# Moving the last stage of an attention kernel into the program block of its heads

### What does this kernel compute?

```python
scores = einsum('bhqd,bhkd->bhqk', Q, K) * D ** -0.5        # 16 heads of D = 64, 4 groups of K and V
scores = scores + rel_pos_bias[:, clip(|q - k|)]
out = einsum('bhqk,bhkd->bhqd', softmax(where(mask, scores, -1e9)), V)
x = x + out.reshape(1024, 16 * 64) @ Wo                     # the output projection
h = layernorm(x) @ weight @ aux_weight1 @ aux_weight2
x = x + tanh(h + bias)
```

### What was edited?

`finish` goes away as a block of its own. Its instructions for each engine stand at the end of that engine's program in the block of `attend`, ordered by the semaphores of `attend`. The transposes use the three PSUM banks of the search (`a_ps`) as a ring where they had four; `acc` and the product of the weights use `s_ps`, the feed-forward product uses `o_ps`, and the SBUF buffers are pieces of `words`. TensorE waits for `s_norm` before every block, and the normalising of block 7 moves behind VectorE's third copy. The product of two weights (`w_ps`) comes ahead of the first transpose. The rest of the layernorm, feed-forward and store is the same text with other buffers.

```diff
-        attend(nc, ins, scr, v_scale, keys, seeking, stores, ending, attn, den)
-        banks.close()
-        finish(nc, ending, attn, den, out)
+        attend(nc, ins, scr, v_scale, keys, seeking, stores, ending, attn, den, out)
...
+        acc, z = s_ps[:, 0:2, :], o_ps
+        w_ps = s_ps[:, 2, 0:2 * P].rearrange("p (i n) -> p i n", n=P)
...
+        def ring(k):
+            return seeking.a_ps[:, k % A_BUFS, :]
+
+        def finish_on_tensor(pe):
+            for bank_read, count in ((s_exp, HEADS * STEPS), (s_copy, HEADS * FAR_PER_HEAD), (s_near, HEADS * NEAR_PER_HEAD),
+                                     (s_max, 2 * HEADS)):
+                pe.wait_ge(bank_read, count)
+            pe.wait_ge(s_in, 80)
+            pe.matmul(w_ps[:, 0, :], w[:, 1, :], w[:, 2, :], start=True, stop=True).then_inc(s_w, 1)
+            for e in range(NE + 1):
+                if e < NE:
+                    pe.wait_ge(s_norm, e + 1)
+                    for half in range(2):
+                        if half == 0 and e >= 2:
+                            pe.wait_ge(s_ev2, e - 1)
+                        if half == 1 and e >= 1:
+                            pe.wait_ge(s_ev, e)
+                        for q in range(4):
+                            mm = pe.transpose(ring(2 * e + half)[:, q * P:(q + 1) * P],
+                                              attn[:, half * 4 + q, e * P:(e + 1) * P], ident[:, :])
+                        mm.then_inc(s_tr, 1)
...
+        def finish_on_vector(dve):
+            for e in range(NE):
+                dve.wait_ge(s_tr, 2 * e + 1)
+                if e >= 2:
+                    dve.wait_ge(s_acc, 2 * (e - 1))
+                dve.tensor_copy(attnT[:, e % 2, 0:512], ring(2 * e)).then_inc(s_ev, 1)
+                if e == 2:
+                    dve.wait_ge(s_osum, 4 * HEADS + 1)
+                    dve.reciprocal(den[:, :, HEADS - 2:HEADS], den[:, :, HEADS - 2:HEADS]).then_inc(s_recip, 1)
+                    dve.wait_ge(s_recip, 2)
+                    normalise(dve, attn, den, NE - 1, s_norm)
...
@@ @block.tensor of attend
             for s in range(LAG):
                 scores(0, s, 1)
             through_heads(slot)
+            finish_on_tensor(pe)
...
-def finish(nc, ending, attn, den, out):
...
-        @block.tensor
-        def _(pe):
-            pe.wait_ge(s_in, 80)
-            for e in range(NE + 1):
-                if e < NE:
-                    if e == NE - 1:
-                        pe.wait_ge(s_norm, 1)
-                    for half in range(2):
-                        if e >= 2:
-                            pe.wait_ge(s_ev if half == 0 else s_ev2, e - 1)
-                        for q in range(4):
-                            mm = pe.transpose(tr[:, (2 * e + half) % 4, q * P:(q + 1) * P],
-                                              attn[:, half * 4 + q, e * P:(e + 1) * P], ident[:, :])
-                        mm.then_inc(s_tr, 1)
-                if e == 0:
-                    pe.matmul(w_ps[:, 0, :], w[:, 1, :], w[:, 2, :], start=True, stop=True).then_inc(s_w, 1)
...
-        @block.vector
-        def _(dve):
-            dve.reciprocal(den[:, :, HEADS - 2:HEADS], den[:, :, HEADS - 2:HEADS]).then_inc(s_den, 1)
-            dve.wait_ge(s_den, 1)
-            normalise(dve, attn, den, NE - 1, s_norm)
```

More of the change, by code:

```diff
@@ L227, in attention @@
         keys = Keys(nc, outer)
-        banks = outer.enter_context(ExitStack())
-        seeking = Seeking(nc, outer, banks)
+        seeking = Seeking(nc, outer)
         stores = Stores(nc, outer)
@@ L285, with __init__ @@
 class Seeking:
-    def __init__(self, nc, ctx, banks):
+    def __init__(self, nc, ctx):
         def sb(name, shape, dt):
@@ L301, in __init__ @@
         self.top = sb("top", [P, 2, BLOCKS], F32)
-        self.a_ps = banks.enter_context(nc.psum_tensor("a_ps", [P, A_BUFS, 512], F32))
+        self.a_ps = ctx.enter_context(nc.psum_tensor("a_ps", [P, A_BUFS, 512], F32))
         words = sb("words", [P, 9344], F32)
+        self.words = words
         self.tab_k = words[:, 0:4096].rearrange("p (c i n) -> p c i n", c=TABLES, i=2)
@@ L1082, in _, with attend @@
             mm.then_inc(s_ones, 1)
-def attend(nc, ins, scr, v_scale, keys, seeking, stores, ending, attn, den):
+def attend(nc, ins, scr, v_scale, keys, seeking, stores, ending, attn, den, out):
     with ExitStack() as ctx:
@@ L1137, in buf @@
             return (h * STEPS + s) % P_BUFS
+        NB, NE = ROWS // P, HEADS * D // P
+        x, ident, wo, w, bias, s_in = ending.x, ending.ident, ending.wo, ending.w, ending.bias, ending.s_in
+        s_copy, s_near = seeking.s_copy, seeking.s_near
+        spare = seeking.words
+        attnT = spare[:, 0:2048].rearrange("p (b n) -> p b n", b=2)
+        x1, xc, sq, res = (spare[:, n:n + ROWS].rearrange("p (r n) -> p r n", n=DM)
+                           for n in range(2048, 6144, ROWS))
@@ new lines, in attend @@
+        hT = spare[:, 6144:7168]
+        y = spare[:, 7168:8192].rearrange("p (r n) -> p r n", n=DM)
+        w_tail, w_all = spare[:, 8192:8320], spare[:, 8320:8448]
+        st = spare[:, 8448:8480].rearrange("p (i n) -> p i n", n=NB)
+        acc, z = s_ps[:, 0:2, :], o_ps
+        w_ps = s_ps[:, 2, 0:2 * P].rearrange("p (i n) -> p i n", n=P)
+        s_tr = sem("f_tr")
+        s_ev = sem("f_ev")
+        s_ev2 = sem("f_ev2")
+        s_acc = sem("f_acc")
+        s_w = sem("f_w")
+        s_wc = sem("f_wc")
@@ new lines, in attend, with rows, blocks @@
+        s_x1 = sem("f_x1")
+        s_ln = sem("f_ln")
+        s_xc = sem("f_xc")
+        s_sq = sem("f_sq")
+        s_sqrt = sem("f_sqrt")
+        s_z = sem("f_z")
+        s_pre = sem("f_pre")
+        s_y = sem("f_y")
+        s_res = sem("f_res")
+        s_out = sem("f_out")
+        s_hT = [sem("f_hT0"), sem("f_hT1")]
+        mean, var, sd, rs = (st[:, i, :] for i in range(4))
+        def rows(half):
+            return slice(half * 4, half * 4 + 4)
+        def blocks(bank_):
+            return bank_.rearrange("p (q n) -> p q n", n=P)
@@ new lines, in ring @@
+        def ring(k):
[19 more added lines that the diff above has]
+                if e == 2:
+                    pe.wait_ge(s_wc, 1)
+                    pe.matmul(w_ps[:, 1, :], w[:, 0, :], w_tail[:, :], start=True, stop=True).then_inc(s_w, 1)
+                if e >= 1:
+                    pe.wait_ge(s_ev, e)
+                    pe.wait_ge(s_ev2, e)
+                    for half in range(2):
+                        for q in range(4):
+                            mm = pe.matmul(acc[:, half, q * P:(q + 1) * P],
+                                           attnT[:, (e - 1) % 2, (half * 4 + q) * P:(half * 4 + q + 1) * P],
+                                           wo[:, e - 1, :], start=(e == 1 and q == 0), stop=(e == NE),
+                                           skip_group_check=True)
+                        mm.then_inc(s_acc, 1)
+            for half in range(2):
+                pe.wait_ge(s_xc, half + 1)
+                for q in range(4):
+                    mm = pe.transpose(ring(half)[:, q * P:(q + 1) * P], xc[:, half * 4 + q, :], ident[:, :])
+                mm.then_inc(s_tr, 1)
+            pe.wait_ge(s_wc, 2)
+            pe.wait_ge(s_o, 2 * HEADS)
+            for half in range(2):
+                pe.wait_ge(s_hT[half], 1)
+                for q in range(4):
+                    mm = pe.matmul(z[:, half, q * P:(q + 1) * P],
+                                   hT[:, (half * 4 + q) * P:(half * 4 + q + 1) * P], w_all[:, :],
+                                   start=True, stop=True)
+                mm.then_inc(s_z, 1)
@@ new lines, in finish_on_vector @@
+        def finish_on_vector(dve):
[4 more added lines that the diff above has]
+                dve.tensor_copy(attnT[:, e % 2, 0:512], ring(2 * e)).then_inc(s_ev, 1)
+                if e == 2:
+                    dve.wait_ge(s_osum, 4 * HEADS + 1)
+                    dve.reciprocal(den[:, :, HEADS - 2:HEADS], den[:, :, HEADS - 2:HEADS]).then_inc(s_recip, 1)
+                    dve.wait_ge(s_recip, 2)
+                    normalise(dve, attn, den, NE - 1, s_norm)
+            dve.wait_ge(s_in, 80)
+            for half in range(2):
+                dve.wait_ge(s_acc, 2 * (NE - 1) + half + 1)
+                dve.tensor_tensor(x1[:, rows(half), :], blocks(acc[:, half, :]), x[:, rows(half), :], ALU.add
+                                  ).then_inc(s_x1, 1)
+                dve.wait_ge(s_x1, half + 1)
+                dve.tensor_reduce(mean[:, rows(half)], x1[:, rows(half), :], AX.X, ALU.add).then_inc(s_ln, 1)
+            dve.wait_ge(s_ln, 2)
+            dve.tensor_scalar(mean, mean, -1.0 / DM, None, ALU.mult).then_inc(s_ln, 1)
+            dve.wait_ge(s_ln, 3)
+            for half in range(2):
+                dve.tensor_tensor(xc[:, rows(half), :], x1[:, rows(half), :],
+                                  mean[:, rows(half)].unsqueeze(2).to_broadcast([P, 4, DM]), ALU.add).then_inc(s_xc, 1)
```

(107 more changed lines are left out.)

### What does the profiler show before the change?

One profiled execution on the slowest core, in us unless ns is written; L12 is line 12 of the kernel. 1 busy time (PEld: TensorE's weight loads), 2 busy tenths in 40 slices (PEclk: granted clock), 3 DMA queues, 4 the chain that ended last, 5 costly groups with the idle time before them and its releaser, 6 DMA issues. The chain is left out here.

```text
span 1852.6 us, 48233 instructions
## 1 busy us (share of the span) xinstructions
PE 1778.6 (96%) x18614; PEld 1136.6 (61%) x18614; DVE 1750.6 (94%) x2765; ACT 1624.8 (88%) x3221; POOL 478.1 (26%) x422
## 2 busy tenths in 40 slices
PE   4897999999999999999999999999999999999997
PEld 1353666666666666666666666666666666666667
DVE  7897999999999999999999999999999999999995
ACT  3677999999999999999999999999999999999963
POOL 4743213222222212232222212132222212122320
PEclk9999999999999999999999999999999999999998
DMA  7674000000113000000113000000112000000100
GB/s 275 202 222 160 7 7 23 6 27 7 38 37 95 7 10 25 2 29 6 41 39 90 8 27 7 6 24 6 44 43 83 8 27 7 7 24 5 36 2 13
DMA packets 49063, 80.35 MB, mean 43 GB/s; under 512 B 6433, under 2 KB 27937, under 8 KB 48833
## 3 DMA queue, kind: packets, MB, share of 16 engines
q1 hardware_dynamic: 48832, 77.26, 13.2%
HBM read 58.71 MB, written 18.53 MB: 42 GB/s over the span
## 5 line engine op out<-in xcount | busy, mean ns | idle before, releaser
L1284 ACT ACTIVATE prob<-s_ps 128x512 f32<-128x512 f32 x1632 | 984.5, 621 | 116.5 <-DVE s_ps L1323 105.3
L1334 DVE TENSOR_TENSOR prob_lo<-prob 128x1024 bf16<-128x1024 f32 (+1 forms) x816 | 866.9, 1065 | 31.5 <-ACT prob L1284 27.4
L425 ACT ACTIVATE words<-a_ps 128x512 bf16<-128x512 f32 x1392 | 843.3, 613 | 11.7 <-PE a_ps L390 9.7
L1254 PE MATMUL o_ps<-values,prob 128*128 128x129 f16 x6528 | 787.5, 221 | 5.1 <-DVE prob_lo L1334 3.9
L1256 PE MATMUL o_ps<-values,prob_lo 128*128 128x65 f16 x6528 | 744.2, 193 | 0.0
L1254 PEld LDWEIGHTS o_ps<-values,prob 128*128 128x128 bf16 x6528 | 604.7, 98 | 210.0 <-issue 9.6
L1256 PEld LDWEIGHTS o_ps<-values,prob_lo 128*128 128x128 bf16 x6528 | 588.0, 98 | 187.0
L1387 POOL TENSOR_TENSOR prob_lo<-prob 128x512 bf16<-128x512 f32 x272 | 338.7, 1245 | 1250.1 <-DVE prob_lo L1334 1250.1
L1235 PE MATMUL s_ps<-q_hihi,k_hilo 128*128 128x512 f16 x1632 | 618.1, 379 | 4.2 <-ACT prob L1284 4.2
L390 PE MATMUL a_ps<-k_seek,q_seek 128*128 128x512 f16 (+1 forms) x1664 | 609.7, 372 | 11.1 <-PEq L554 6.5
L1236 PE MATMUL s_ps<-q_low,k_high 128*128 128x512 f16 x1632 | 618.2, 379 | 0.0
(11 more groups left out here) (131 smaller groups left out, 605.4 us busy)
## 6 DMA issues: line engine op xcount, KB each, us to landing
words<-bias_scr SPq DMA_DIRECT2D x16, 896.0 KB, 4.6
v_scr<-vst SPq DMA_DIRECT2D x13, 516.0 KB, 4.9
values<-v_scr SPq DMA_DIRECT2D x24, 258.0 KB, 2.8
k_scr<-parts SPq DMA_DIRECT2D x12, 512.0 KB, 4.0
k_hilo<-k_scr SPq DMA_DIRECT2D x48, 128.0 KB, 2.9
q_scr<-parts SPq DMA_DIRECT2D x8, 512.0 KB, 3.6
q_hihi<-q_scr SPq DMA_DIRECT2D x64, 64.0 KB, 2.3
ctxT<-in_ctxT SPq DMA_DIRECT2D x13, 256.0 KB, 5.7
```

The costliest lines, as they stand in the source:

```text
L425: act.activation(to, seeking.a_ps[:, bank(u, i), 0:w], ACT.Copy).then_inc(seeking.s_copy, 1)
L1254: pe.matmul(acc, prob_hi[:, buf(h, s), rows, 1], values[:, t, :], start=(place == 0 and r % 2 == 0), stop=False, skip_group_check=True)
L1284: act.activation(prob[:, buf(h, s), :], s_ps[:, s % S_BUFS, :], ACT.Exp, scale=1.0 / SCALE).then_inc(s_exp, 1)
L1334: dve.tensor_tensor(prob_lo[:, bufs, :], prob[:, bufs, :], prob_hi[:, bufs, :, 1], ALU.subtract).then_inc(s_lo, 1)
```

### How fast was the old version?

| | before |
|---|---|
| median of 3 runs, us | 1854.41 |
| lowest and highest, us | 1851.31, 1854.60 |
| the profiled execution's own time, us | 1854.45 |
| its span in the profile, us | 1852.6 |
| busy: TensorE, VectorE, ScalarE, GpSimd | 96%, 94%, 88%, 26% |
| last product with the values begins, us from the start | 1813.94 |
| first transpose of `finish` begins | 1816.09 |
| last product of the output projection ends | 1838.67 |

### What did the forecast say?

TensorE was taken to bound the kernel, without a gap from first transpose to end of output projection. Gains of 1.85 us (pause) and 1.75 us (clock) sum to 3.6 us, taking 1854.4 to 1850.8 us, range 1848.8 to 1853.2 us.

### What happened to the run time?

The kernel needs nearly the same time, 0.15% less.

| | before | after |
|---|---|---|
| median of 22 runs each, us | 1853.79 | 1851.01 |
| lowest to highest, us | 1851.01 to 1856.76 | 1848.85 to 1853.36 |
| ratio to before, 95% interval | | 0.9985 [0.9979, 0.9991] |
| the profiled execution's own time, us | 1854.45 | 1852.38 |
| its span, us | 1852.6 | 1850.5 |

The kernel became 2.8 us faster (1853.79 times 0.0015; by the interval 1.7 to 3.9 us). The profiled executions differ by 3.48 us in the stretch that the change touches and by 0.07 us the other way behind it. The forecast started from 1854.4 us, the median of the first 3 runs of before; over 22 runs it is 1853.79 us.

What follows compares the result with a forecast made beforehand.

Steps and rivals of the forecast that it cites:

- A pause of 1.95 us goes: Block border, between the last product with the values and the first transpose: about 0.1 us of TensorE's wait left, 1.85 us gained.
- The clock does not fall after it: First transposes, weights pair and second transposes: at 2.4 GHz they take 1.96 us instead of 3.71 us, 1.75 us gained.
- The block border itself: Border of the blocks before the ending: TensorE's 1.95 us wait there was the only cost named for it.
- The ring of three banks doesn't bind: Transposes of the ending: VectorE's copy takes 0.69 us with 2.19 us idle ahead, so nothing on the path should pay.
- Reciprocal and normalising of block 7 fit between two copies: VectorE in the ending: both fit into the 2.19 us idle time ahead of a copy, at no cost on the path.
- The price that the forecast gave for a binding ring: Slower case: TensorE waits out a 0.69 us copy in each of seven blocks, 4.8 us, ending at about 1855.6 us.
- The tail stays as it is: From layernorm to the store, after the output projection: no change in time.
- within 0.2%: Outcome class for the whole kernel's time against before: chance 0.49.
- faster by over 0.2%: Outcome class for the whole kernel's time against before: chance 0.46.

### Why was the prediction right, and what it left out?

The kernel became faster by 2.8 us, from 1853.79 to 1851.01 us (ratio 0.9985 [0.9979, 0.9991]), because TensorE no longer stands still between the last product with the values and the transposes of the ending, and because its clock therefore stays at 2.4 GHz. In the profiled executions the time from the start of that last product to the end of the output projection, called the stretch here, fell from 24.73 to 21.25 us.

- **A pause of 1.95 us goes.** The forecast kept 0.1 us of it and so gained 1.85 us. Right, with a size 0.11 us too small: the first work of the ending begins 0.19 us after the start of the last product, where it was 2.15 us, so 1.96 us went. With TensorE in the new kernel made to wait for GpSimd's last sum but kept busy meanwhile by products that nobody reads, so that only the early start was undone, the stretch grew by 1.84 us (23.09 against 21.25 us), 1.73 us of it the late start itself.
- **The clock does not fall after it, worth 1.75 us.** Right in the mechanism, with a size 0.22 us too large: the forecast took the first eighteen matmuls from 3.71 us to the 1.96 us of their steady pace, and they took 2.18 us, so 1.53 us came back. Of the 0.22 us, 0.14 us is the ring (below) and 0.08 us the pair for the weights. What shows the clock as the cause is the wait for GpSimd's last sum once more, now with TensorE idle in it: the granted clock was 0.51 and the stretch 24.68 us, 1.59 us more than with TensorE kept busy in the same wait. The Trainium skill (TensorE: Matmul & The Clock Gate, section "What's actually happening") lists two states of TensorE's clock, 1.2 and 2.4 GHz, and lets recent activity of the engine decide between them. The traces agree: 0.50 after the pause and 1.00 without it.
- **The block border itself.** The forecast gave it no price beyond the pause, and that held: with the one added wait for GpSimd and no border, the stretch was within 0.05 us of before (24.68 and 24.73 us), and the kernel took 1854.56 us, which can't be told from before (ratio 1.0001 [0.9992, 1.001]).
- **The ring of three banks doesn't bind.** Nearly right: at one place it does. The fourth half block of transposes needs the bank that VectorE's first copy frees at 1816.91 us, and TensorE's weight loads pause for 0.15 us just before, from 1816.81 to 1816.97 us. It is the only place where the profile after shows TensorE held up by a bank.
- **Reciprocal and normalising of block 7 fit between two copies.** Right: they stand between the third copy and the fourth, and VectorE is still idle for 0.77 us behind them. But the forecast took this for a cost that stays hidden, and missed that moving them is a condition of the whole gain. With these two put back ahead of VectorE's first copy and all else kept, TensorE stopped 2.20 us for that copy, the clock fell to 0.50 soon after, the stretch was 25.18 us and the kernel took 1855.09 us, ratio 1.0005 [0.9996, 1.0015]: nothing left of the gain. Here the three banks bind, since the fourth half block needs the bank of the first. A fourth bank would not have helped much, by an estimate from the same trace that no run tests: half a block of transposes later (0.44 us, half of 0.87 us) the projection of block 0 needs the same copy, so some 1.8 us of the stop would be left. The price that the forecast gave for a binding ring, one copy in each of seven blocks or 4.8 us, had the wrong form; what threatened was one wait at the start, and the low clock behind it.
- **The tail stays as it is.** Right in sum, 13.93 and 14.00 us, not inside. Before, the chain has the layernorm's eight transposes at 1.68 us, and then waits for ScalarE's load of a function table (1.28 us). After, the transposes run at full clock, the clock falls later, and the feed-forward product takes 3.67 us on the chain. In sum 0.07 us was lost.

The sum was 3.6 us; the traces show 3.4 us (3.48 less 0.07), the times 2.8 us with an interval of 1.7 to 3.9 us, which holds both. That the forecast of 1850.8 us lies only 0.2 us from the measured 1851.01 us is in part luck: it started from 1854.4 us, the median of 3 runs, 0.6 us above that of 22, and its gain is 0.8 us larger than that in the times. Between "within 0.2%" and "faster by over 0.2%" the chances were nearly even; the measured 0.15% fell on the side of within.

What stays open: whether the border gains or loses some tenths of a microsecond can't be seen in times. In the kernel before, border kept, with TensorE kept busy up to it by products that nobody reads, 1.21 us of the stretch came back and not 1.59 us. The projection of block 0 took 2.05 us there and not 1.79 us, because its weight loads stood idle for 0.24 us until VectorE's first copy, behind the normalising, had ended. The first eight transposes took 1.06 us against a steady 0.87 us. The same 0.19 us more stands where TensorE waited for GpSimd with no border (0.41 us for the pair for the weights against 0.22 us), so it isn't the border's own; what makes it was not taken apart.

### What carries over to other kernels?

A border between program blocks makes every engine wait for the last work of all the others. Where the engine that bounds the work is TensorE, this is paid as its idle time, and again as its half clock after it: here 1.84 us and 1.59 us. A single wait for the same last work, without a border, cost as much here, so the wait is what has to go. For that, the first consumers on the other engines must be early too: look at what stands ahead of the first copy, and at how few banks lie between. For a change of a few microseconds in a kernel whose runs scatter by as much, compare the distance between two marks of the traces around the change, not the spans.

### What did the runs show of the hardware?

- Three pauses of TensorE of 1.75, 1.95 and 2.20 us were each followed by a granted clock of 0.50. The first comes from the added wait for GpSimd, the second from the border, the third from the normalising put back ahead of VectorE's first copy. After the first two it was low as soon as work began again; after the third it read 1.00 for the first microsecond of work and 0.62, then 0.50 after that. Each is from one profiled execution. That the pause is the cause is shown for the first: with the same wait filled by products, the clock read 1.00.
- Products that nobody reads kept the clock up: eight of 512 columns in 1.73 us, with 1.00 in all windows of the next microseconds, though the pause that they fill comes from another engine.
- The profiled executions of before, after and the four experiments begin their last product with the values between 1811.88 and 1815.83 us. The head loop has no part in this: an early GpSimd instruction stands 1.32 us later after than before, and the last product 1.31 us later.
